# Attention and gated mixing over 16 batches: last five score maxima by tile, two maxima an iteration earlier, head loads and tail reordered

## What was changed

The last five score tiles are computed in the order 8, 10, 9, 12, 11, which alternates between banks, and VectorE takes one maximum of 256 columns for each; a second tile of a bank waits until the maximum of the first has been read. Scores 7, 8 and 10 stand before the key product. The maxima of banks 1 and 2 are taken in the preceding iteration. Two products by values stand behind the shift. The bias of the maximum is split off in three operations over both query halves. In the head the first context is loaded first, the late constants later, and the first Newton step runs on VectorE; in the tail the residual goes before the gated value.

```diff
@@ -36,7 +36,7 @@
-SCORE_ORDER = tuple(range(10)) + (12, 10, 11)
+SCORE_ORDER = tuple(range(8)) + (8, 10, 9, 12, 11)
 BANK_TILES = ((0, 1), (2, 3), (4, 5), (6, 7), (8, 9), (10, 12), (11,))
@@ -146,7 +146,7 @@
         tops, joined = sb("tops", [P, 2 * SQ]), sb("joined", [P, SQ])
-        top = sb("top", [P, QT])
+        top, top_biased = sb("top", [P, QT]), sb("top_biased", [P, QT, GROUPS])
         top_cols = sb("top_cols", [P, QT, GROUPS, 32])
@@ -255,7 +255,8 @@
         COMBINED, K_RSTD = 6, 5
-        TOP_STEPS = 6
+        TOP_STEPS = 8
         block = stack.enter_context(nc.Block())
@@ -341,9 +342,9 @@
                 if b.n == -2:
-                    load_xq(new)
+                    load_first_raw()
                     load_xt(new)
-                    load_first_raw()
+                    sp.wait_ge(raw_in[0], 16)
                     load_raw(b.shift(3))
@@ -463,7 +464,7 @@
                 if not c.first(2):
-                    pool.wait_ge(top_split, c.shift(-2).upto(2, 1))
+                    pool.wait_ge(top_split, c.shift(-2).upto(3, 2))
                 stand_alone()
@@ -492,7 +493,6 @@
                     query_roots(new)
-                    newton(new)
                     return
@@ -533,7 +533,7 @@
                 if c.first(1):
-                    pe.wait_ge(first_keys, i // 4 + 1)
+                    pe.wait_ge(first_keys, max(i // 4 + 1, min(bank_of(i) - 1, len(FIRST_PARTS))))
                 else:
@@ -544,6 +544,10 @@
                     pe.wait_ge(y_evac, c.shift(-2).upto(2, 2))
+                n = SCORE_ORDER.index(i)
+                if not begins and n > 8:
+                    pe.wait_ge(top_steps, c.upto(TOP_STEPS, 5 + SCORE_ORDER.index(BANK_TILES[bank][1 - BANK_TILES[bank].index(i)]) - 8))
@@ -555,7 +559,7 @@
             def transpose_top_cols(c):
-                pe.wait_ge(top_split, c.upto(2, 2))
+                pe.wait_ge(top_split, c.upto(3, 3))
@@ -702,32 +706,37 @@
                 do(scores, b, 6)
+                do(scores, b, 7)
                 do(queries, nxt)
-                do(scores, b, 7)
+                do(scores, b, 8)
+                do(scores, b, 10)
                 if prev.last():
                 do(receptance, old)
-                for i in SCORE_ORDER[8:]:
+                for i in (9, 12, 11):
                     do(scores, b, i)
                 if not prev.last():
-                    for n in range(0, 5):
+                    for n in range(0, 3):
                         do(pv, prev, 1, n)
                         keep_clock_up(n_ps, 5)
-                    for n in range(5, 10):
+                    for n in range(3, 8):
                         do(pv, prev, 1, n)
                         keep_clock_up(n_ps, 3)
-                    for n in range(10, KT):
+                    for n in range(8, 11):
                         do(pv, prev, 1, n)
                     do(shift_scores, b, n)
+                if not prev.last():
+                    for n in range(11, KT):
+                        do(pv, prev, 1, n)
                 do(transpose_queries, nxt)
@@ -767,6 +776,9 @@
                 act.dma_start(bc[:, :, :], norms[0:4, :].unsqueeze(0).broadcast_to([P, 4, D])).then_inc(consts_in, 16)
+                act.dma_start(xq[0][:, :, :], x_tiles[0]).then_inc(xq_in[0], 16)
+            def load_late_constants():
                 act.dma_start(late_bc[:, :, :], norms[4:8, :].unsqueeze(0).broadcast_to([P, 4, D])).then_inc(late_consts_in, 16)
@@ -892,6 +904,7 @@
                     roots(new)
+                    load_late_constants()
                     return
@@ -912,8 +925,8 @@
                     roots(new)
+                do(begin_tops, nxt)
                 do(normalise_x1, prev)
-                do(begin_tops, nxt)
                 do(copy_y, prev)
@@ -944,6 +957,9 @@
                                         ALU.mult).then_inc(q_consts, 1)
+            def query_matrix():
                 dve.wait_ge(q_consts, 8)
@@ -1005,6 +1021,22 @@
+            def first_newton():
+                c = Batch(0)
+                st = stats[0][:, :, :].rearrange("p j s -> p (j s)")
+                dve.wait_ge(stats_done, 1)
+                nc.vector.tensor_scalar(half_var[:, :], of_tiles(st, SQUARES)[:, 0:KT], -0.5 / D, -0.5 * EPS, ALU.mult,
+                                        ALU.add).then_inc(combined, 1)
+                dve.wait_ge(combined, 1)
+                dve.wait_ge(roots_done, 1)
+                nc.vector.tensor_tensor(newton_a[:, :], half_var[:, :], first_rstd[:, :], ALU.mult).then_inc(combined, 1)
+                dve.wait_ge(combined, 2)
+                nc.vector.tensor_tensor(newton_b[:, :], newton_a[:, :], first_rstd[:, :], ALU.mult).then_inc(combined, 2)
+                dve.wait_ge(combined, 4)
+                nc.vector.scalar_tensor_tensor(rstd[0][:, 0:KT], newton_b[:, :], 1.5, first_rstd[:, :], ALU.add,
+                                               ALU.mult).then_inc(combined, 1)
             def scale_first_keys(n):
@@ -1043,15 +1075,20 @@
             def join_maxima(c):
-                dve.wait_ge(top_steps, c.upto(TOP_STEPS, 5))
+                dve.wait_ge(top_steps, c.upto(TOP_STEPS, 3))
                 if not c.first(1):
-            def maximum_of_last(c):
-                dve.wait_ge(scores_done, c.upto(KT, KT))
-                dve.wait_ge(top_steps, c.upto(TOP_STEPS, 6))
-                nc.vector.tensor_tensor(joined[:, :], joined[:, :], scores_at(SCORE_ORDER[-1]), ALU.max).then_inc(tops_joined, 1)
+            def maximum_of_tile(c, n):
+                dve.wait_ge(scores_done, c.upto(KT, n + 1))
+                dve.wait_ge(top_steps, c.upto(TOP_STEPS, n - 4))
+                last = nc.vector.tensor_tensor(joined[:, :], joined[:, :], scores_at(SCORE_ORDER[n]), ALU.max)
+                if n == KT - 1:
+                    last.then_inc(tops_joined, 1)
+                else:
+                    last.then_inc(top_steps, 1)
@@ -1063,16 +1100,16 @@
                     dve.wait_ge(top_rows_done, c.upto(1, 0))
-                for t in range(QT):
-                    bias = q_b2[c.parity][:, t:t + 1]
-                    last = nc.vector.tensor_scalar(top_cols[:, t, :, 0:1].bitcast(f32r),
-                                                   top[:, t:t + 1].unsqueeze(2).broadcast_to([P, GROUPS, 1]), bias, bias,
-                                                   ALU.add, ALU.subtract)
-                last.then_inc(top_split, 1)
-                dve.wait_ge(top_split, c.upto(2, 1))
-                nc.vector.tensor_tensor(top_cols[:, :, :, 1].bitcast(f32r),
-                                        top[:, :].unsqueeze(2).broadcast_to([P, QT, GROUPS]), top_cols[:, :, :, 0],
+                shape = [P, QT, GROUPS]
+                bias = q_b2[c.parity][:, :].unsqueeze(2).broadcast_to(shape)
+                nc.vector.tensor_tensor(top_biased[:, :, :], top[:, :].unsqueeze(2).broadcast_to(shape), bias,
+                                        ALU.add).then_inc(top_split, 1)
+                dve.wait_ge(top_split, c.upto(3, 1))
+                nc.vector.tensor_tensor(top_cols[:, :, :, 0].bitcast(f32r), top_biased[:, :, :], bias,
                                         ALU.subtract).then_inc(top_split, 1)
+                dve.wait_ge(top_split, c.upto(3, 2))
+                nc.vector.tensor_tensor(top_cols[:, :, :, 1].bitcast(f32r), top[:, :].unsqueeze(2).broadcast_to(shape),
+                                        top_cols[:, :, :, 0], ALU.subtract).then_inc(top_split, 1)
@@ -1175,59 +1212,66 @@
                     statistics_x(new)
-                    statistics(new, range(0, FIRST_TILES // 2))
                     query_constants()
-                    statistics(new, range(FIRST_TILES // 2, PAIRS - 1))
+                    statistics(new, range(0, PAIRS - 1))
+                    query_matrix()
+                    first_newton()
                     return
                     statistics_x(new)
+                    maximum(nxt, 1)
                     statistics(new, range(0, PAIRS - 1))
+                    maximum(nxt, 2)
                     gate_constants()
                     last_key_squared()
-                if not prev.last():
-                    do(read_values, prev, 0)
-                for bank in range(1, 3):
-                    do(maximum, b, bank)
                 if b.n == 0:
                     turn_rstd(nxt)
-                for bank in range(3, 6):
-                    do(maximum, b, bank)
+                do(maximum, b, 3)
                 do(join_maxima, b)
-                do(maximum_of_last, b)
+                for n in (8, 9):
+                    do(maximum_of_tile, b, n)
                 if b.n != 0:
                     do(statistics, third, range(0, 1))
+                for n in (10, 11, 12):
+                    do(maximum_of_tile, b, n)
+                if b.n != 0:
+                    do(statistics, third, range(1, 2))
                 do(split_maximum, b)
```

(18 more changed lines are left out.)

## What the kernel has to compute

```python
def _layernorm(x, w, b):
    mu = jnp.mean(x, axis=-1, keepdims=True)
    var = jnp.mean(jnp.square(x - mu), axis=-1, keepdims=True)
    return (x - mu) * jax.lax.rsqrt(var + EPS) * w + b
def _L0_xattn_ref(query, key, value, ...):
    q, k, v = layernorms 1, 2, 3 of query, key, value
    qk = jnp.einsum('bqd,bkd->bqk', q, k)
    probs = jax.nn.softmax(qk / inv_scale_factor, axis=2)
    return _layernorm(jnp.einsum('bqk,bkd->bqd', probs, v), ln4_w, ln4_b)
def _L0_ffn_ref(x, W_r, W_k, W_v, mu_r, mu_k):
    x_prev = x shifted by one row
    xr = mu_r * x + (1.0 - mu_r) * x_prev
    xk = mu_k * x + (1.0 - mu_k) * x_prev
    r = jax.nn.sigmoid(jnp.einsum('btc,dc->btd', xr, W_r))
    k = jnp.einsum('btc,dc->btd', xk, W_k)
    return r * jnp.einsum('btc,dc->btd', jnp.square(jax.nn.relu(k)), W_v)
x = x + jnp.tanh(g_xattn[0]) * _L0_xattn_ref(_layernorm(x), ctx, ctx, ...)
x = x + jnp.tanh(g_ffn[0]) * _L0_ffn_ref(_layernorm(x), ...)
```

## Baseline

| | |
|---|---|
| time, median of 3 runs | 321.47 us (321.14 to 321.49) |
| the profiled execution's own time | 319.38 us |
| its span in the trace | 317.5 us |
| mean granted TensorE clock | 0.981 |
| TensorE matmul busy | 279.0 us, 88% of the span |
| VectorE busy | 234.2 us, 74% |
| ScalarE busy | 199.8 us, 63% |
| GpSimd busy | 113.9 us, 36% |
| `rstd_rows` read, median from issue to landing | 6.5 us |
| first scaling of keys in the head starts at | 17.20 us |

### Its profile

One profiled execution on the slowest core, in us unless ns is written; L12 is line 12 of the kernel. 1 busy time (PEld: TensorE's weight loads), 2 busy tenths in 40 slices (PEclk: granted clock), 3 DMA queues, 4 the chain that ended last, 5 costly groups with the idle time before them and its releaser, 6 DMA issues.

```text
span 317.5 us, 6093 instructions
## 1 busy us (share of the span) xinstructions
PE 279.0 (88%) x1845; PEld 238.6 (75%) x1845; DVE 234.2 (74%) x621; ACT 199.8 (63%) x533; POOL 113.9 (36%) x285
## 2 busy tenths in 40 slices
PE   7298898999999999998999989999989999999954
PEld 7187776787777778787777777788878787777943
DVE  0676978796969878786969688887879685857532
ACT  3141727677676759485876767694958677575652
POOL 2051332525161625335152616153352524040520
PEclk9789999999999999999999999999999999999997
DMA  7935966664739191935567392919360624000000
GB/s 181 331 93 125 337 179 203 147 213 132 244 70 304 54 301 42 255 102 212 166 149 227 85 286 58 298 48 256 102 242 8 157 96 129 0 18 2 17 19 17
DMA packets 50752, 46.85 MB, mean 148 GB/s; under 512 B 3872, under 2 KB 48544, under 8 KB 50720
## 3 DMA queue, kind: packets, MB, share of 16 engines
q1 hardware_dynamic: 50144, 45.73, 50.3%
q10 hardware_dynamic: 576, 0.73, 1.1%
HBM read 44.11 MB, written 2.34 MB: 146 GB/s over the span
## 4 chain that ended last, share of the span: by engine, by line
PE 43%; DVE 16%; issue 12%; POOL 9%; DMA 8%; ACT 6%; POOLq 0%; ACTq 0%; DVEq 0%
PE s_ps L548 16%; PE n_ps L598 12%; DMA rstd_rows<-rstd_line 6%; PE s_ps L528 6%; POOL mixed_k L454 3%; PE n_ps L655 3%; POOL mixed_r L454 3%; DVE tops L1043 2%; PE s_ps L673 2%; DVE stats L997 2%; ACT part_k L864 2%; DVE top_cols L1068 2%; PE n_ps L662 2%; ACT probs L844 2%; POOL r L488 2%
## 5 line engine op out<-in xcount | busy, mean ns | idle before, releaser
L598 PE MATMUL n_ps<-raw,probs 128*128 128x130 f32 x780 | 112.4, 276 | 1.3 <-DVE o L1085 1.3
L598 PEld LDWEIGHTS n_ps<-raw,probs 128*128 128x128 f32 x780 | 106.6, 191 | 6.4 <-DVE o L1085 1.7
L548 PE MATMUL s_ps<-q,keys_t 128*128 128x256 f32 x416 | 110.0, 380 | 1.2 <-issue 0.9
L844 ACT ACTIVATE probs<-s_ps,log_rstd 128x256 f32<-128x256 f32 x208 | 79.6, 515 | 9.6 <-PE s_ps L571 9.6
L1043 DVE TENSOR_TENSOR tops<-tops,s_ps 128x512 f32<-128x512 f32 x80 | 54.8, 685 | 26.8 <-PE s_ps L548 23.1
L548 PEld LDWEIGHTS s_ps<-q,keys_t 128*128 128x128 f32 x416 | 69.6, 191 | 6.1 <-issue 1.6
L488 POOL TENSOR_TENSOR r<-ve,minus_half 128x2 f32<-128x2 f32 x32 | 22.7, 710 | 104.1 <-DVE ve L1111 104.1
L997 DVE BATCH_NORM_STATS2 stats<-raw 128x6 f32<-128x256 f32 x112 | 40.3, 412 | 5.6 <-DMA raw<-in_ctx 5.5
L1031 DVE TENSOR_TENSOR keys_t<-ct,rstd_rows 128x1664 f32<-128x1664 f32 x15 | 28.4, 1893 | 4.0 <-DMA rstd_rows<-rstd_line 4.0
L827 ACT ACTIVATE s_ps<-zeros 128x256 f32<-128x256 f32 x16 | 6.2, 388 | 31.6 <-DVE top L1060 31.6
L872 ACT ACTIVATE k_relu<-n_ps 128x256 f32<-128x256 f32 x15 | 5.8, 384 | 21.5 <-PE n_ps L662 21.5
(11 more groups left out here) (114 smaller groups left out, 422.2 us busy)
## 6 DMA issues: line engine op xcount, KB each, us to landing
raw<-in_ctx SPq DMA_DIRECT2D x15, 832.0 KB, 10.8
ct<-in_ctx_t SPq DMA_DIRECT2D x15, 832.0 KB, 8.1
rstd_rows<-rstd_line SPq DMA_DIRECT2D x15, 832.0 KB, 6.5
xq<-in_x SPq DMA_DIRECT2D x16, 128.0 KB, 10.0
xt<-in_x_t SPq DMA_DIRECT2D x16, 128.0 KB, 8.0
out_x<-result SPq DMA_DIRECT2D x16, 128.0 KB, 1.8
raw<-in_ctx SPq DMA_DIRECT2D x1, 448.0 KB, 8.6
raw<-in_ctx SPq DMA_DIRECT2D x1, 384.0 KB, 7.3
```

What stands on the lines that cost most here:

```text
L548: nc.tensor.matmul(scores_at(i), keys_t[p][:, i * P:(i + 1) * P], q[p][:, :], start=begins, stop=True, skip_group_check=True).then_inc(sco ...
L598: last = nc.tensor.matmul(u_at(c, t), probs[c.parity][0:r, i, t * P:(t + 1) * P], raw[c.ring][0:r, i, :], start=n == 0, stop=n == KT - 1, ...
L844: nc.scalar.activation(probs[p][:, i, :], scores_at(i), ACT.Exp, bias=log_rstd[p][:, i:i + 1]).then_inc(exp_done, 1)
```

## On the chip

New time over old: 1.0157, so slower.

The changed kernel took 327.24 us in the median of 4 runs (324.88 to 330.42), against 321.47 us before. The ratio to the kernel before is 1.0157 (95% interval 1.0104 to 1.0210): it is slower by 1.6%. A run that takes over 1.5% more than the fastest of the same kernel is left out of the ratios; here it is the one of 330.42 us, at a granted TensorE clock of 0.950 (0.968 to 0.974 in the others).

The account below looks back on a forecast made before the run. The prediction took VectorE and the rstd row's transfer to take over from TensorE as the loop's bound. From 321.5 us it subtracted 3 (loop), 2 (head) and 2.3 (tail), giving 314.2, rounded to 314 us, range 306 to 320.

Parts of the forecast that it names:

- TensorE's gaps close: Loop: filling TensorE's waits of about 0.6 and 0.3 us a batch takes it alone from 17.65 to about 16.6 us.
- The loop closes over VectorE and the transfer: Loop: 9.35 us from key normalisation to transpose, 1.66 to the read's issue, 6.5 of reading, together 17.5 us a batch.
- the batch falls by 0.2 us: Loop: the batch falls from 17.65 to 17.5 us, by some 0.2 us, which gives 3 us over fourteen batches.
- A median of the transfer stands for the loop: Loop: the read back of the rstd row was counted at its median of 6.5 us in the batch.
- The head gains 2 us: Head: loading what is needed first and a Newton step on VectorE gain 2 us, partly held back by late constants.
- The tail gains 2.3 us: Tail: the residual ahead of the gated value removes most of the 3.74 us stand before the last root, 2.3 us.
- The way to the other side: Loop: the read back takes 7.2 us beside other loads, the batch 18.2 us, the kernel about 325 us; slower 0.10.

## Looking back

### Why the prediction was wrong

The forecast was 314 us; the kernel took 327.24 us, slower than the 321.47 us of before. The main cause of that outcome is the two maxima that VectorE now takes one iteration early. In the loop they stand between the normalisation of one batch's keys and the transpose that sends the next row of rstd off, so the normalisation waits for its transfer in every batch, 18.8 us in all (4.0 us before). With only the transpose moved ahead of them, and of the last two pairs of statistics, the kernel took 317.67 us, 9.6 us less. In the head the first of them holds up the statistics of batch 1; with both taken behind these statistics and nothing else changed it took 323.93 us, 3.3 us less, and with both edits 311.27 us. By the starts of the transposes in the two traces the head missed its term by 9.8 us (2 us of gain forecast, 7.8 us of loss), the loop by 8.5 us (3 us of gain forecast, 5.5 us of loss), and the tail went 3.1 us the other way.

- **TensorE's gaps close, and alone it could run a batch in 16.6 us: right, the number in part by luck.** The gaps of 0.6 and 0.3 us taken from the 17.65 us of the forecast give 16.75 us, and taken from the true mean batch of 17.15 us they give 16.25 us. With the row sent earlier the median batch was 16.65 us, and several took 16.5 us, with TensorE busy for 16.1 us of it.
- **The loop closes over VectorE and the transfer, 9.35 us on VectorE + 1.66 us to the issue + 6.5 us of reading = 17.5 us: right.** The stretch on VectorE measured 9.33 us, the issue 1.65 us, the read 6.2 us in the median (17.2 us together; the median batch was 17.10 us). With the means of the 13 batches, 9.44 us on VectorE and 6.47 us of reading, the same sum gives 17.56 us, and the mean batch was 17.57 us.
- **So the batch falls by 0.2 us, 3 us in all: wrong, and this is the step that failed in the loop.** The batch of before was taken as 17.65 us from one pair of transposes, the second longest of the 13. Over the 13 batches of the loop it was 17.15 us in the mean and 17.29 us in the median. Against the mean the same 17.5 us is a loss of 0.35 us a batch, 5 us over the fourteen batches of the forecast; the traces differ by 5.5 us over 13. The right sum was compared with the wrong number.
- **A median of the transfer stands for the loop: only half right.** Before, a batch of 17.3 us hid a read of up to about 7.4 us (9.03 us from transpose to normalisation less 1.65 us to the issue); a read of 7.2 us cost nothing, and one of 7.9 us a wait of 0.45 us. In a closed loop each late read is paid in full: the median batch even fell from 17.29 to 17.10 us, the 0.2 us of the forecast, and the batches of 18.12, 18.39 and 21.60 us made the loss. The last had a read of 8.6 us, 3.40 us in which TensorE stood, and behind that stand 4.3 us at a granted clock of 0.50. The trace of before already had reads of 7.2 and 7.9 us at the same two places of the loop as the two latest ones.
- **The head gains 2 us: wrong, sign and cause.** To the second transpose it lost 7.8 us. The forecast saw the transfers in order of need and the late constants, but not that VectorE's first maximum stands in front of the statistics of batch 1: it waited 3.79 us for the scores. Then score tile 9 waited 5.32 us for the maximum of tile 8, which stands behind the late transpose. Nor did the new order of loads bring anything, because x now landed behind the constants, and its statistics started at 8.16 us, not 3.14; the first scaling of the keys stood at 17.25 us, as before (17.20). With x loaded first again it stood at 15.13 us, and the kernel took 323.80 us.
- **The tail gains 2.3 us: right.** The wait between the last two roots on GpSimd fell from 3.74 to 1.42 us. From the last transpose to the end the kernel gained 5.4 us, but 2.1 us of it lie between the last transpose and its normalisation, where the two maxima stood before and stand in front of the transpose now: they moved into the loop's share. From the last normalisation to the end the gain is 3.3 us.
- **The way to the other side, a read of 7.2 us in each batch and 325 us: near in time, not in form.** The median read was no longer than before. Single late reads and the head did it.

That the loop's loss comes from the place of the maxima and not from TensorE's new order or the maxima per tile is shown by the two opposite edits: with the transpose ahead of them 317.67 us, with the maxima back in their own iteration 321.03 us, the wait for the row falling from 18.8 to 5.3 and 4.7 us. The second keeps less, since the maxima per tile then make TensorE wait 0.6 us a batch. That it is not just a gain which any order would show is shown by the kernel before with its transpose 1.3 us earlier: 319.77 us against 321.21 us beside it. The read itself moved by only 0.5 us there, so this is a weak test; the stronger ground is that the loop of the kernel before waits for the row for 1.8 us in all. Why single reads land late (8.6 us against a median of 6.2) stays open; they are the same ones in every trace, so chance alone does not explain it. The tail was not tried alone; its gain is read from the traces.

### What to carry to other kernels

Before moving work within an engine's program, look for what leaves the core and comes back: work put between the consumer of one round and the sender of the next lengthens a closed loop through the transfer, even if the engine is only 74% busy. Send the row first and do the work behind it, and look at the queue that sends it too: here the store of a result, issued between the row's write and its read, took back 0.8 of the 2.2 us. Judge such a loop by its slack against the latest transfer, not the median one; both stand in the trace of before (6.5 and 7.9 us). Where a mark in the trace is itself moved, measure by a second one as well. Take the length of a batch before from all batches, since here the one in the window was 0.5 us too long, more than the effect in question.

### What the runs showed of the hardware

A stand of TensorE was paid twice: 3.40 us without work, and then 4.3 us of work at a granted clock of 0.50 (1.2 of 2.4 GHz), in a batch that took 4.5 us more than the median one. In the head a stand of 5.32 us was likewise followed by 2.9 us of scores at 0.50, and batch 0 had a mean granted clock of 0.82, which was 1.00 before.

The read of the row, 832 KB, took 5.8 to 8.6 us from issue to landing over the eight traces, with medians of 6.1 to 6.6 us, and the tenth and twelfth of the fifteen were later than the median in every one.

The first load of x, of 128 KB, landed by 3.1 us as the first on SyncE's queue and by 8.2 us as the third on ScalarE's queue, issued 0.93 us later, behind two loads of constants and beside the context. The Trainium skill, page "DMA: Bandwidth & Descriptors", section "Issuing engines are not separate DMA queues", says that transfers issued by different engines share the same 16 DMA engines and interleave; the 8.2 us agree with that, since another queue did not keep x from waiting. No run separates this from x's later place behind the constants.
